# Cross-attention and expert FFN on one core: denominators carried in the left-over keys' product, no zeroing products, a transposed copy moved to VectorE, and pieces of the last half moved to earlier slots

## The chip, the cores and the metric

The kernel runs on 1 core of one Trainium2 chip. The metric is the time of one execution in microseconds (us) of the device; the time before is the median of three runs. TensorE (PE) does the matmuls, ScalarE (ACT) the exponentials and many copies, VectorE (DVE) the maxima and element-wise work, GpSimd (POOL) small side work, SyncE (SP) issues the DMAs. PEld is the weight load that goes ahead of each matmul.

## The reference, cut to what matters

```python
# x: 1 x 1024 x 128, ctx: 1 x 6404 x 96, 16 heads of 8
xn, cn = layernorm(layernorm(x)) , layernorm(ctx)
q, k, v = xn @ q_w + q_b, cn @ k_w + k_b, cn @ v_w + v_b
w = softmax(q k^T / sqrt(8))              # over the 6404 keys, per head
x = x + w v                               # heads put side by side: 128 columns
x = x + ffn(layernorm(x))                 # RMS norm, 8 experts of low rank beside a shared base,
                                          # the best 2 of them weighted by a softmax gate
```

## The kernel before, in words

Keys are taken 128 at a time: 6400 of them are 50 blocks, and 4 **left-over** keys (`NL = 4`) are handled apart, for all heads at once. The main loop runs over 32 halves `m` (16 heads, two halves of 512 queries each); a half has 25 **slots** of two key blocks. In a slot TensorE makes two score blocks (`score`, L1319, into a ring of three PSUM banks `ST`), ScalarE takes the exponential of each (L789, into the ring `probs`), and TensorE multiplies them with the values three slots later (`v_products`, L1331, four column tiles, into `AC`). Beside that TensorE makes score blocks for the row maxima of later heads (L1257), which VectorE reduces (L974). A value tile has the 8 columns of a head and a ninth of ones, so that its ninth row sums the probabilities: the softmax **denominator**.

Finished sums of heads 0 to 14 go to memory (`y_parts`) and come back in half 30 as `y_num` (120 rows: 15 heads of 8, 1024 queries) and `y_den` (15 rows). The sums of head 15 are still in `AC` at the end.

All that does not fit in a slot's main work is set by hand into slots by `beside(m, slot)`: in half 30 the transposes of the left-over probabilities (`left_transpose`, L1342, slots 21 to 24, two a slot), in half 31 the joining of the output. There is an output tile for each of eight groups `a` of 128 queries, four to a half `hf`, three or one to a PSUM bank (`y_tile`). `y_product(a, 0)` adds the left-over keys: weights `left_pt` (64 rows: 16 heads by 4 keys), moving operand `v_left` (64 rows by 144 columns: 128 values, 16 denominators). Before it, the first tile of a bank zeroes the whole bank by a product with rows of `q_max` that hold zeros (L1357). `y_product(a, 1)` adds `y_num` (L1362) and, by a second product, `y_den` (L1364). `y_last(hf)` adds head 15 (L1372). Then VectorE divides, adds to x and normalises (`attention_out`, `second_norm`, L1033 to L885), TensorE transposes the result (`norm_transposes`, L1392) and makes the gate's logits (`logits`, L1383); ScalarE's exponential of these is `gate_exp(0)` (L796).

The transposes of half 30 lie in PSUM (`MX`). ScalarE copies them to `left_pt` in one instruction of 64 x 1024 (L780), which stands in its queue ahead of the exponentials of half 31, slot 0. Each engine works its instructions off in the written order and waits on semaphores: what stands behind a waiting instruction waits too. After half 31 TensorE goes on with the FFN.

Of the kernel before, what the change touches and what calls it, by code (L numbers as in the profile page):

```python
# [24 lines left out]
def xattn_ffn(nc, x, ctx_in, q_w, q_b, k_w, k_b, v_w, v_b, ln_g, ln_b, tln_g, tln_b,  # L25
# [9 lines left out]
    H = 16  # L35
# [43 lines left out]
    LEFT_AT = 20  # L79
    GATE_AT = 24  # L80
    HA = TA // 2
# [69 lines left out]
    with ctx:  # L151
# [20 lines left out]
        left_max = sb("left_max", [128, TA, H])  # L172
        v_left = sb("v_left", [H * NL, H * YW])
        ident = sb("ident", [128, 128])
# [18 lines left out]
        y_num = space2[:, 0:2 * T].rearrange("p (i t) -> p i t", i=2)  # L193
        y_den = space2[0:H - 1, 2 * T:4 * T].rearrange("p (i t) -> p i t", i=2)
        la_sb = space2[:, 0:2 * T].rearrange("p (m t) -> p m t", m=2)
# [53 lines left out]
        left_p = op0_w[:, 0:TA * H * NL].rearrange("p (a n) -> p a n", a=TA)  # L249
        left_pt = op0_w[0:H * NL, 512:512 + T]  # L250
        tmp = op0_w[:, 1536:1536 + T].rearrange("p (a d) -> p a d", a=TA)
# [239 lines left out]
        def _(pool):  # L491
# [42 lines left out]
            pool.sem_inc(S["masks_ready"], 1)  # L534
            step(g.memset(minus_half[:, :], -0.5))
            for c in range(2):
                step(g.tensor_tensor(sum_sel[:, c, :], ident[:, 32 * c:32 * c + YW],
                                     ident[:, 64 + 32 * c:64 + 32 * c + YW], ALU.add))
# [93 lines left out]
        def _(act):  # L632
# [135 lines left out]
            def half(m):  # L768

                for i in range(SL):  # L770
# [4 lines left out]
                    if m == HALVES - 2 and i == LEFT_AT:  # L775
                        act.wait_ge(S["lz_ready"], 1)
                        s.activation(left_p, left_scores[:, :, :], ACT.Exp).then_inc(S["lp_ready"], 1)
                    if m == HALVES - 1 and i == 0:
                        act.wait_ge(S["lpt_ps"], 1)
                        s.activation(left_pt.rearrange("n (g p c) -> n g p c", g=2, p=128),  # L780
                                     MX[0:H * NL, 0:2, :].rearrange("n g (c p) -> n g p c", p=128),
                                     ACT.Copy).then_inc(S["lpt_ready"], 1)
                    if m == HALVES - 1 and i == GATE_AT:
# [71 lines left out]
        def _(dve):  # L855
# [92 lines left out]
            def left_keys(st):  # L948
# [8 lines left out]
                elif st == 2:  # L957
                    dve.wait_ge(S["lv_ps"], 1)
                    v.tensor_tensor(v_left[:, 0:D].rearrange("p (h d) -> p h d", h=H),
                                    MX[0:H * NL, 1, 0:D].rearrange("p (h d) -> p h d", h=H),  # L960
                                    left_mask[:, :].unsqueeze(2).to_broadcast([H * NL, H, DH]), ALU.mult)
                    v.tensor_copy(v_left[:, D:D + 1], left_mask[:, H - 1:H])
                    v.tensor_copy(v_left[:, D + 1:D + H], left_mask[:, 0:H - 1]).then_inc(S["lv_ready"], 1)
                elif st == 3:
                    dve.wait_ge(S["ls_copied"], 1)
                    v.tensor_reduce(left_max[:, :, :], left_scores[:, :, :].rearrange("p a (h n) -> p a h n", n=NL),
                                    axis=AX.X, op=ALU.max).then_inc(S["ls_ready"], 1)
# [53 lines left out]
            v.tensor_tensor(y_num[0:D - DH, 0, :], y_num[0:D - DH, 0, :], y_num[0:D - DH, 1, :], ALU.add)  # L1021
            v.tensor_tensor(y_den[:, 0, :], y_den[:, 0, :], y_den[:, 1, :], ALU.add).then_inc(S["y_sum"], 1)
            dve.wait_ge(vh_ready, H)
# [142 lines left out]
        def _(pe):  # L1166
# [179 lines left out]
            def y_product(a, part):  # L1346

                q = slice(a * 128, (a + 1) * 128)
                if a == 0 and part == 0:
                    pe.wait_ge(S["lpt_ready"], 1)  # L1350
                if a == 0 and part == 1:
                    pe.wait_ge(S["y_sum"], 1)
                if part == 0:
                    if a % HA % 3 == 0:

                        w = min(3, HA - a % HA) * H * YW
                        p.matmul(y_tile(a, 0, w), q_max[1][0:QR, 0:128], k_op[1][0:QR, 0:w],  # L1357
                                 start=True, stop=False, skip_group_check=True)
                    p.matmul(y_tile(a, 0, H * YW), left_pt[:, q], v_left[:, :],
                             start=False, stop=False, skip_group_check=True)  # L1360
                else:
                    p.matmul(y_tile(a, 0, D), y_num[0:D - DH, 0, q], ident[0:D - DH, :],  # L1362
                             start=False, stop=False, skip_group_check=True)
                    p.matmul(y_tile(a, D + 1, D + H), y_den[:, 0, q], ident[0:H - 1, 0:H - 1],  # L1364
                             start=False, stop=False, skip_group_check=True)
# [29 lines left out]
            def beside(m, slot):  # L1395

                if m == HALVES - 2:
# [3 lines left out]
                    return  # L1401
                if 1 <= slot < 9 or 10 <= slot < 18:
                    hf, i = slot // 10, (slot - 1) % 9
                    y_product(hf * HA + i % HA, i // HA)
                if slot == 9:
                    y_last(0)
                if slot == 19:
                    norm_transposes(0)
                if slot == 21:
                    logits(0)  # L1410
# [184 lines left out]
```

## Time and profile before

| | us |
|---|---|
| median of three runs | 1128.55 (1129.92, 1125.98, 1128.55) |
| the profiled execution's own time | 1127.15 |
| its span, from first to last instruction | 1125.4 |
| PE busy in the span | 1076.6 (96%) |
| ACT busy | 951.9 (85%) |
| DVE busy | 1017.1 (90%) |
| POOL busy | 105.3 (9%) |

The shares are means over stages. The change touches the last of the 32 halves, from 1000.74 us (its first score) to 1037.99 us (the end of its last exponential), and the FFN follows up to the span's end. In that half a slot's length is the distance from one first score to the next; in the timeline below these are the rows of L1319.

### The profile page before, as it was taken

The numbers are of one execution on the slowest core, as the hardware profiler recorded it, in microseconds if no ns is written. First come the engines' busy times: TensorE is split into PE (matmuls) and PEld (weight loads), VectorE is DVE, ScalarE is ACT, GpSimd is POOL, SyncE is SP. The second block draws the span as 40 slices with busy tenths as digits, with TensorE's granted clock in tenths as the row PEclk, the third lists the DMA queues.
The fourth block names the chain that finished last, engine by engine and source line by source line (L and its number), as shares of the span: only waits on it lengthen the run. The fifth ranks groups of instructions, "written<-read, shape, count | busy, mean of one in ns | idle before, by whom it ended". The sixth has DMA issues, their size and how long they took to land.

```text
span 1125.4 us, 25611 instructions
## 1 busy us (share of the span) xinstructions
PE 1076.6 (96%) x10329; PEld 339.1 (30%) x10329; DVE 1017.1 (90%) x1129; ACT 951.9 (85%) x1769; POOL 105.3 (9%) x206
## 2 busy tenths in 40 slices
PE   3885999999999999999999999999999999999998
PEld 1441222222222222222222222222222222234466
DVE  7799999999999999999999999999999999923643
ACT  3660899999999999999999999999999999987521
POOL 6670000000000000000000000000000000000232
PEclk9897899999999999999999999999999999999999
DMA  5342015111111111111111111110102020110000
GB/s 164 123 125 75 9 35 102 34 40 34 39 35 39 34 40 34 39 35 39 34 40 34 40 34 39 28 45 26 47 18 55 18 56 6 27 23 1 0 1 19
DMA packets 50536, 46.94 MB, mean 42 GB/s; under 512 B 24883, under 2 KB 41637, under 8 KB 50291
## 3 DMA queue, kind: packets, MB, share of 16 engines
q1 hardware_dynamic: 49467, 45.25, 15.0%
q8 instruction: 81, 1.33, 0.6%
q14 instruction: 36, 0.29, 0.1%
q10 hardware_dynamic: 952, 0.07, 0.1%
HBM read 36.44 MB, written 8.45 MB: 40 GB/s over the span
## 4 chain that ended last, share of the span: by engine, by line
PE 47%; ACT 34%; DVE 14%; issue 3%; SPq 1%; DMA 1%; POOL 0%; ACTq 0%; DVEq 0%
ACT probs L789 33%; PE AC L1331 19%; PE PS L1319 12%; DVE space L974 11%; PE PS L1257 6%; PE PS L1498 2%; PE PS L1523 1%; PE PS L1511 1%; PE PS L1458 1%; SPq L414 1%; DVE bn L911 1%; DVE space L885 0%; DMA x_sb<-in_x 0%; PE PS L1481 0%; PE PS L1525 0%
## 5 line engine op out<-in xcount | busy, mean ns | idle before, releaser
L974 DVE TENSOR_REDUCE space<-PS 128x2 f32<-128x984 f32 (+1 forms) x832 | 927.9, 1182 | 19.7 <-PE PS L1257 19.6
L789 ACT ACTIVATE probs<-PS 128x512 f32<-128x512 f32 x1600 | 865.1, 597 | 45.6 <-PE PS L1319 23.3
L1331 PE MATMUL AC<-probs,v_head 128*32 128x256 f32 x6400 | 507.6, 391 | 0.0
L1257 PE MATMUL PS<-k_op,q_max 64*128 64x492 bf16 (+1 forms) x1664 | 478.4, 389 | 18.7 <-DVE space L974 17.7
L1319 PE MATMUL PS<-q_exp,k_op 64*128 64x512 bf16 x1600 | 490.2, 383 | 5.5 <-ACT probs L789 5.5
L1331 PEld LDWEIGHTS AC<-probs,v_head 128*32 128x32 f32 x6400 | 128.0, 108 | 312.0 <-ACT probs L789 285.8
L1319 PEld LDWEIGHTS PS<-q_exp,k_op 64*128 64x128 bf16 x1600 | 107.5, 102 | 340.1 <-ACT probs L789 320.0
L1257 PEld LDWEIGHTS PS<-k_op,q_max 64*128 64x128 bf16 x1664 | 99.6, 109 | 50.8 <-DVE space L974 34.8
L593 POOL TENSOR_TENSOR mparts_all<-negmax,zero 128x4 bf16<-128x4 f32 x32 | 6.4, 199 | 800.4 <-DVE negmax L984 800.4
L823 ACT ACTIVATE k_op<-k_op 128x512 f32<-128x512 f32 x16 | 10.0, 627 | 31.7 <-DVE k_op L1136 31.7
L1136 DVE TENSOR_TENSOR k_op<-PS,space 128x1024 f32<-128x1024 f32 x16 | 19.5, 1223 | 14.4 <-PE PS L1498 14.4
L1498 PE MATMUL PS<-space,b_t 128*128 128x512 f32 x64 | 29.6, 592 | 0.0
L627 POOL TENSOR_TENSOR probs<-k_op 128x512 f32<-128x512 f32 x16 | 20.3, 1268 | 34.0 <-ACT k_op L823 34.0
L1033 DVE RECIPROCAL rden<-PS 128x48 f32<-128x48 f32 (+1 forms) x4 | 1.4, 349 | 23.9 <-PE PS L1372 23.9
L664 ACT ACTIVATE space<-PS,cols 96x512 f32<-96x512 f32 (+1 forms) x13 | 9.8, 757 | 13.5 <-PE AC L1209 10.1
L1201 PE MATMUL PS<-space,kw_sb 128*128 128x512 f32 (+1 forms) x26 | 17.0, 740 | 3.3 <-ACT space L664 3.3
L709 ACT ACTIVATE v_all<-AC 128x512 f32<-128x512 f32 (+1 forms) x13 | 7.4, 568 | 12.5 <-PE AC L1209 12.5
L789 ACT ACT_TABLE_LOAD x1 | 1.3, 1283 | 18.9 <-PE PS L1319 18.9
L1523 PE MATMUL PS<-w_t,probs 128*128 128x128 f32 x128 | 16.9, 275 | 0.0
L1523 PEld LDWEIGHTS PS<-w_t,probs 128*128 128x128 f32 x128 | 16.0, 192 | 2.4 <-issue 2.4
L1498 PEld LDWEIGHTS PS<-space,b_t 128*128 128x128 f32 x64 | 11.8, 190 | 13.4 <-issue 12.7
L575 POOL TENSOR_TENSOR space<-space 128x512 bf16<-128x512 f32 (+1 forms) x13 | 14.6, 1119 | 14.1 <-ACT space L704 14.1
(190 smaller groups left out, 388.1 us busy)
## 6 DMA issues: line engine op xcount, KB each, us to landing
k_op<-k_parts SPq DMA_DIRECT2D x60, 192.0 KB
k_parts<-space SPq DMA_DIRECT2D x12, 384.0 KB, 2.9
k_op<-k_parts SPq DMA_DIRECT2D x30, 120.0 KB
q_max<-q_parts SPq DMA_DIRECT2D x64, 56.0 KB
q_exp<-q_parts SPq DMA_DIRECT2D x64, 56.0 KB
k_op<-k_parts SPq DMA_DIRECT2D x30, 96.0 KB
k_op<-k_parts SPq DMA_DIRECT2D x60, 32.0 KB
q_parts<-space SPq DMA_DIRECT2D x7, 256.0 KB, 3.2
```

Of the source, the lines that this page charges most:

```text
L414: sp.dma_start(b_nat[:, i, c, :].rearrange("p (e r) -> p e r", e=E), b[:, c * 128:(c + 1) * 128, :].rearrange("e p r -> p e r")).then_inc( ...
L575: g.tensor_tensor(k_split[c % 2][:, 2, o:o + w], k_rest[:, gi % 2, 0:w], k_split[c % 2][:, 1, o:o + w], ALU.subtract).then_inc(S["k_lo"], 1)
L627: g.tensor_tensor(act_t[:, u % 2, c, :], uv_t[:, n_h % HR, 0, :], uv_t[:, n_h % HR, 1, :], ALU.mult).then_inc(S["act_ready"], 1)
L789: s.activation(probs_n[:, (2 * i + g) % PB, :], ST[:, n % 3, :], ACT.Exp).then_inc(exp_done, 1)
L974: v.tensor_reduce(blockmax[m // 2 % 2][:, a:a + 2, kb], MU[:, n % 2 * 2:n % 2 * 2 + 2, 0:w], axis=AX.X, op=ALU.max).then_inc(mx_done, 1)
L1136: v.tensor_tensor(uv_t[:, i % HR, :, :].rearrange("p m t -> p (m t)"), SC[:, i % 2, :], base[hf][:, c, :, :].rearrange("p m t -> p (m t)") ...
L1201: p.matmul(SCB[:, 1 + gi % 2, 0:w], kw_sb[:, :], kn_t[:, gi % KNR, 0:w], start=True, stop=True).then_inc(S["k_ps"], 1)
L1257: ins = p.matmul(MU[:, n % 2 * 2 + g, 0:w], q_max[m % NQ][rows, :].rearrange("r (p c) -> r c p", c=HA)[:, 2 * i + g, :], k_op[par][rows, n ...
L1319: p.matmul(ST[:, n % 3, :], k_op[m // 2 % 2][rows, j * 128:(j + 1) * 128], q_exp[m % 2][rows, :], start=True, stop=True).then_inc(st_done, 1)
L1331: ins = p.matmul(AC[32 * q:32 * q + VW, a0:a0 + HALF // 2], v_head[m // 2 % 2][:, j, :], probs_n[:, j % PB, c0:c0 + HALF // 2], start=(i = ...
L1498: ins = p.matmul(SC[:, n_h % 2, m * HALF:(m + 1) * HALF], b_t[:, m, c * 128:(c + 1) * 128], la_slot[:, sl, m, hf * HALF:(hf + 1) * HALF], ...
L1523: p.matmul(down_tile(u, q), act_t[:, u % 2, c, q * 128:(q + 1) * 128], w_t[:, 2, c * 128:(c + 1) * 128], start=(c == 0), stop=False)
```

## The change

`v_left` and `left_pt` get 15 more rows (64 to 78). In `v_left` these rows are zero but for an identity of 15 x 15 over the denominators of heads 0 to 14, written once by GpSimd at the start of the program (a memset and a copy more in its queue, ahead of `sum_sel`). In `left_pt` they are the sums `y_den`, which VectorE's addition now writes there; `y_den` is loaded to partitions 64 to 78. So `y_product(a, 0)` is one product of 79 rows, and the product of L1364 is gone. The first tile of a bank starts with `start=True`, and the four zeroing products are gone. VectorE, not ScalarE, copies the transposes to `left_pt`, in two instructions of 64 x 512. The pieces in half 31 start at slot 0, not 1, and those of the second half of the queries follow without an empty slot: `y_last(0)` stands in slot 8 (was 9), the second group in slots 9 to 16 (was 10 to 17), `norm_transposes(0)` in slot 17 (was 19), `logits(0)` in slot 19 (was 21), `gate_exp(0)` ahead of the exponentials of slot 22 (was 24).

```diff
-    GATE_AT = 24
+    GATE_AT = 22
+    NLR = H * NL
+    NLD = NLR + H - 1
...
-        v_left = sb("v_left", [H * NL, H * YW])
+        v_left = sb("v_left", [NLD, H * YW])
...
-        y_den = space2[0:H - 1, 2 * T:4 * T].rearrange("p (i t) -> p i t", i=2)
+        y_den = space2[NLR:NLD, 2 * T:4 * T].rearrange("p (i t) -> p i t", i=2)
...
-        left_pt = op0_w[0:H * NL, 512:512 + T]
+        left_pt = op0_w[0:NLD, 512:512 + T]
...
+            step(g.memset(v_left[NLR:NLD, :], 0.0))
+            step(g.tensor_copy(v_left[NLR:NLD, D + 1:D + H], ident[NLR:NLD, NLR:NLD]))
...
-                    if m == HALVES - 1 and i == 0:
-                        act.wait_ge(S["lpt_ps"], 1)
-                        s.activation(left_pt.rearrange("n (g p c) -> n g p c", g=2, p=128),
-                                     MX[0:H * NL, 0:2, :].rearrange("n g (c p) -> n g p c", p=128),
-                                     ACT.Copy).then_inc(S["lpt_ready"], 1)
...
-            v.tensor_tensor(y_den[:, 0, :], y_den[:, 0, :], y_den[:, 1, :], ALU.add).then_inc(S["y_sum"], 1)
+            v.tensor_tensor(left_pt[NLR:NLD, :], y_den[:, 0, :], y_den[:, 1, :], ALU.add).then_inc(S["y_sum"], 1)
+            dve.wait_ge(S["lpt_ps"], 1)
+            for g in range(2):
+                v.tensor_copy(left_pt[0:NLR, g * HALF:(g + 1) * HALF].rearrange("n (p c) -> n p c", p=128),
+                              MX[0:NLR, g, :].rearrange("n (c p) -> n p c", p=128)).then_inc(S["lpt_ready"], 1)
...
-                if a == 0 and part == 0:
-                    pe.wait_ge(S["lpt_ready"], 1)
-                if a == 0 and part == 1:
-                    pe.wait_ge(S["y_sum"], 1)
                 if part == 0:
-                    if a % HA % 3 == 0:
-
-                        w = min(3, HA - a % HA) * H * YW
-                        p.matmul(y_tile(a, 0, w), q_max[1][0:QR, 0:128], k_op[1][0:QR, 0:w],
-                                 start=True, stop=False, skip_group_check=True)
+                    if a == 0:
+                        pe.wait_ge(S["y_sum"], 1)
+                        pe.wait_ge(S["lpt_ready"], 2)
                     p.matmul(y_tile(a, 0, H * YW), left_pt[:, q], v_left[:, :],
-                             start=False, stop=False, skip_group_check=True)
+                             start=(a % HA % 3 == 0), stop=False, skip_group_check=True)
                 else:
                     p.matmul(y_tile(a, 0, D), y_num[0:D - DH, 0, q], ident[0:D - DH, :],
-                             start=False, stop=False, skip_group_check=True)
-                    p.matmul(y_tile(a, D + 1, D + H), y_den[:, 0, q], ident[0:H - 1, 0:H - 1],
                              start=False, stop=False, skip_group_check=True)
...
-                if 1 <= slot < 9 or 10 <= slot < 18:
-                    hf, i = slot // 10, (slot - 1) % 9
+                if slot < 8 or 9 <= slot < 17:
+                    hf, i = slot // 9, slot % 9
                     y_product(hf * HA + i % HA, i // HA)
-                if slot == 9:
+                if slot == 8:
                     y_last(0)
+                if slot == 17:
+                    norm_transposes(0)
                 if slot == 19:
-                    norm_transposes(0)
-                if slot == 21:
                     logits(0)
```

On TensorE, in the first slots of half 31, this stands in a row before (`q_exp` and `k_op` are the operands of the scores, `PS` is PSUM; L1357 is the zeroing product, L1359 the left-over keys' product):

```order
L1319 MATMUL PS<-q_exp,k_op 128x512 [waits exp_done,q_loaded,mrow_loaded]
L1319 MATMUL PS<-q_exp,k_op 128x512 [waits exp_done]
L1331 MATMUL AC<-probs,v_head 32x256 [waits exp_done]
L1331 MATMUL AC<-probs,v_head 32x256 x3
L1319 MATMUL PS<-q_exp,k_op 128x512 [waits exp_done] x2
L1357 MATMUL PS<-k_op,q_max 128x432 [waits lpt_ready]
L1359 MATMUL PS<-v_left,k_op 128x144
L1331 MATMUL AC<-probs,v_head 32x256 [waits exp_done]
L1331 MATMUL AC<-probs,v_head 32x256 x3
```

and this after the change, where L1356 is the left-over keys' product, with the lines of the changed file:

```order
L1322 MATMUL PS<-q_exp,k_op 128x512 [waits exp_done,q_loaded,mrow_loaded]
L1322 MATMUL PS<-q_exp,k_op 128x512 [waits exp_done]
L1356 MATMUL PS<-v_left,k_op 128x144 [waits lpt_ready,y_sum]
L1334 MATMUL AC<-probs,v_head 32x256 [waits exp_done]
L1334 MATMUL AC<-probs,v_head 32x256 x3
L1322 MATMUL PS<-q_exp,k_op 128x512 [waits exp_done] x2
L1356 MATMUL PS<-v_left,k_op 128x144
L1334 MATMUL AC<-probs,v_head 32x256 [waits exp_done]
L1334 MATMUL AC<-probs,v_head 32x256 x3
```

The waiting product moved from slot 1 to slot 0, ahead of that slot's value products, and the zeroing product is gone.

On VectorE, after the last row maxima, the copies stand between the additions of the loaded sums and the division of the first output tiles (`rden`, L1036 after the change, waits `y_ps`):

```order
L1013 TENSOR_TENSOR left_scores<-left_scores,mparts_all 128x512 [waits dve_link]
L1020 TENSOR_TENSOR space2<-space2 120x1024 [waits y_loaded]
L1021 TENSOR_TENSOR k_op0<-space2 15x1024
L1024 COPY k_op0<-PS 64x512 [waits lpt_ps]
L1024 COPY k_op0<-PS 64x512
L1036 RECIPROCAL rden<-PS 128x48 [waits y_ps,vh_ready]
```

Before, the same place had no copies, and the addition of 15 x 1024 wrote to `space2`:

```order
L1014 TENSOR_TENSOR left_scores<-left_scores,mparts_all 128x512 [waits dve_link]
L1021 TENSOR_TENSOR space2<-space2 120x1024 [waits y_loaded]
L1022 TENSOR_TENSOR space2<-space2 15x1024
L1033 RECIPROCAL rden<-PS 128x48 [waits y_ps,vh_ready]
L1034 TENSOR_TENSOR k_op0<-PS,rden 128x3x120 [waits dve_link]
```

VectorE's queue got the two copies, and ScalarE's lost the one of L780.

## Rows read from the trace of the kernel before

**Rows 1.** Stretches: last half, then the rest; length, each engine's busy time, clock, DMA

```profile
1000.74:1037.99 37.25, 36.37 (x342) 17.27 (x338) 7.68 (x35) 27.89 (x54) 1.04 (x1) 1.00 0.00 1
1037.99:1125.40 87.41, 83.55 (x364) 49.78 (x356) 45.61 (x105) 25.98 (x44) 23.75 (x21) 1.00 0.02 7
```

**Rows 2.** Timeline, slots 0 to 5: start, length, engine, instruction, count [idle before <-releaser]

```profile
999.83 0.41 PE L1342 MATMUL PS<-ident,k_op 128*64 128x128 f32 x2
...
1000.74 0.39 PE L1319 MATMUL PS<-q_exp,k_op 64*128 64x512 bf16 x2
1000.97 1.01 ACT L780 ACTIVATE k_op<-PS 64x1024 f32<-64x1024 f32 x1
...
1002.51 0.39 PE L1319 MATMUL PS<-q_exp,k_op 64*128 64x512 bf16 x1 [0.50 <-ACT probs L789]
...
1004.13 0.39 PE L1319 MATMUL PS<-q_exp,k_op 64*128 64x512 bf16 x2
...
1004.35 0.41 PE L1359 MATMUL PS<-v_left,k_op 64*128 64x144 f32 x2
...
1005.26 0.39 PE L1319 MATMUL PS<-q_exp,k_op 64*128 64x512 bf16 x2
...
1006.52 0.39 PE L1319 MATMUL PS<-q_exp,k_op 64*128 64x512 bf16 x1 [0.38 <-ACT probs L789]
...
1007.44 1.07 PE L1331 MATMUL AC<-probs,v_head 128*32 128x256 f32 x16
```

**Rows 3.** Timeline, slot 5, first of eight slots with the products of `y_num`, `y_den`

```profile
1008.44 0.39 PE L1319 MATMUL PS<-q_exp,k_op 64*128 64x512 bf16 x2
...
1008.76 0.49 PE L1362 MATMUL PS<-ident,space 120*128 120x128 f32 x2
...
1009.18 0.39 PE L1364 MATMUL PS<-ident,space 15*128 15x15 f32 x2
...
1009.50 0.64 PE L1331 MATMUL AC<-probs,v_head 128*32 128x256 f32 x8
...
1010.07 0.39 PE L1319 MATMUL PS<-q_exp,k_op 64*128 64x512 bf16 x2
```

**Rows 4.** Timeline, slots 9 to 14: PE's rows

```profile
1014.96 0.39 PE L1319 MATMUL PS<-q_exp,k_op 64*128 64x512 bf16 x2
...
1016.84 0.39 PE L1319 MATMUL PS<-q_exp,k_op 64*128 64x512 bf16 x2
...
1017.16 0.35 PE L1357 MATMUL PS<-k_op,q_max 8*128 8x432 bf16 x1
...
1017.44 0.51 PE L1359 MATMUL PS<-v_left,k_op 64*128 64x144 f32 x2
...
1017.88 0.64 PE L1331 MATMUL AC<-probs,v_head 128*32 128x256 f32 x8
...
1018.45 0.39 PE L1319 MATMUL PS<-q_exp,k_op 64*128 64x512 bf16 x2
...
1022.21 0.39 PE L1319 MATMUL PS<-q_exp,k_op 64*128 64x512 bf16 x2
```

**Rows 5.** Timeline: ACT's pace in half 30, slot 18, the last exponentials

```profile
984.75 10.01 ACT L789 ACTIVATE probs<-PS 128x512 f32<-128x512 f32 x19
...
1028.73 0.39 PE L1319 MATMUL PS<-q_exp,k_op 64*128 64x512 bf16 x2
...
1036.88 1.11 ACT L789 ACTIVATE probs<-PS 128x512 f32<-128x512 f32 x2
```

**Rows 6.** Timeline, DVE: the normalised output of the first tiles; a PSUM read of 512

```profile
1022.42 1.12 DVE L885 TENSOR_SCALAR v_all<-x_sb,mvx,rx 128x128 f32<-128x128 f32 x4
...
1078.55 0.69 DVE L1109 TENSOR_TENSOR space<-PS,space 128x512 f32<-128x512 f32 x1 [2.21 <-PE PS L1511]
```

**Rows 7.** Timeline, POOL: its first wait after the constants

```profile
19.27 1.45 POOL L547 TENSOR_SCALAR space<-space,stat 128x96 f32<-128x96 f32 x2 [3.38 <-DVEq L931]
```

More of the change, by code:

```diff
@@ L958, in left_keys @@
                     dve.wait_ge(S["lv_ps"], 1)
-                    v.tensor_tensor(v_left[:, 0:D].rearrange("p (h d) -> p h d", h=H),
+                    v.tensor_tensor(v_left[0:NLR, 0:D].rearrange("p (h d) -> p h d", h=H),
                                     MX[0:H * NL, 1, 0:D].rearrange("p (h d) -> p h d", h=H),
                                     left_mask[:, :].unsqueeze(2).to_broadcast([H * NL, H, DH]), ALU.mult)
-                    v.tensor_copy(v_left[:, D:D + 1], left_mask[:, H - 1:H])
-                    v.tensor_copy(v_left[:, D + 1:D + H], left_mask[:, 0:H - 1]).then_inc(S["lv_ready"], 1)
+                    v.tensor_copy(v_left[0:NLR, D:D + 1], left_mask[:, H - 1:H])
+                    v.tensor_copy(v_left[0:NLR, D + 1:D + H], left_mask[:, 0:H - 1]).then_inc(S["lv_ready"], 1)
                 elif st == 3:
```

## The prediction

> **What bounds the kernel now.** I read the busy times by stretch first, then the timeline of the last half slot by slot, then single rows for prices. In the last half TensorE is busy 36.37 of 37.25 us and ScalarE 27.89, at a granted clock of 1.00, the 2.4 GHz level; in the rest TensorE is busy 83.55 of 87.41 us [rows 1]. So the last half is TensorE's, and so is what follows: I let the FFN start earlier by what the half gains and keep its 87.41 us. Within the half two kinds of slot must be told apart. A slot with nothing beside it costs TensorE 0.32 us for the two scores (1008.44 to 1008.76) and 0.57 for the value products (1009.50 to 1010.07) [rows 3], 0.89 in all; ScalarE needs 10.01 / 19 = 0.527 us for an exponential where it never waits [rows 5], 1.05 a slot. Empty slots thus go at ScalarE's pace, slots with a piece of more than 0.16 us at TensorE's. Only in the latter does a removed product shorten anything.
>
> **Prices of the pieces before.** In slot 5 the product of `y_num` takes 0.42 us (1008.76 to 1009.18) and that of `y_den` 0.32 (to 1009.50); the slot takes 1.63 [rows 3]. Eight slots are like it. The slot of `y_last` takes 1.88 (1014.96 to 1016.84), and the four slots with left-over keys from there 5.37 together (to 1022.21) [rows 4]. Of these, slot 10 shows a zeroing product of 0.28 (1017.16 to 1017.44) and a left-over product of 0.44 (to 1017.88); slot 11, without zeroing, takes 1.13 less a rounding (its neighbour of slot 2 runs from 1004.13 to 1005.26 [rows 2]), so the left-over product costs only 1.13 - 0.89 = 0.24 there.
>
> **Why 0.24 in one slot and 0.44 in the next.** In slot 2 the product starts at 1004.35, 0.22 after the first score, while `y_num`'s starts 0.32 after it [rows 2, 3]. Scores and left-over product both use 64 rows of the array; the second score lies on the other half of the rows. After a zeroing product (8 rows) this is lost and the price is 0.44 [rows 4]. The changed product has 79 rows. The nearest row is the one of `y_num` with 120 rows, 0.42, or the exposed 0.44 of the same 144 columns. I take 0.44, so a changed slot with left-over keys costs 0.32 + 0.44 + 0.57 = 1.33, and lower bound 1.13. The removed zeroing is thus paid for: four slots cost 5.37 before and 4 x 1.33 = 5.32 now.
> The Trainium skill, TensorEngine Tiling (Array Packing), section Tiling Modes, says that different tiles of one mode run weight loads and matmuls in parallel, and that a change of the mode drains the engine. That speaks against this change, since 79 rows no longer fit a half of the array; by that rule the slot is 1.33, without it 1.13. The rows agree as far as they go: 0.22 after the first score for 64 rows, 0.32 for 120.
>
> **The removed product of `y_den`.** Eight products of 0.32 go, from slots that TensorE sets. A slot with `y_num` alone is 0.32 + 0.42 + 0.57 = 1.31, above ScalarE's 1.05, so all of it counts: 8 x 0.32 = 2.56 us.
>
> **The copy.** ScalarE's copy of 1.01 us starts at 1000.97 and delays the exponentials of slot 0, so that the second score of slot 1 waits until 1002.51 [rows 2]. It goes. In its place TensorE itself waits in slot 0 for two VectorE copies, and the value products of slot 0 and all later scores are queued behind that wait. The transposes end at 999.83 + 0.41 = 1000.24 [rows 2]; VectorE is free (7.68 us busy in the half [rows 1]). The trace has no such copy. The nearest row, a VectorE read of 512 PSUM columns, takes 0.69 [rows 6], the ScalarE copy of 1024 columns with the same stride 1.01 [rows 2]. I take 2 x 0.69 and bound it by 1.01 in all and by twice 0.69 each, for a stride that might cost. So the product starts at about 1001.65 (estimate from these rows), and slot 1 at 1001.65 + 0.44 + 0.57 = 1002.66. ScalarE does slot 0's exponentials meanwhile and is not what is late.
>
> **The sum, slot by slot.** Slots 1 and 2 at 1.33 put slot 3 at 1005.32, against 1005.26 before [rows 2]. From there the second score of slot 4 came 1.26 later (1006.52), released by slot 3's exponentials; that stays, 1006.58. Then 0.32, `y_num` 0.42 and two groups of value products, 1.00 (1007.44 to 1008.44 [rows 2, 3]): slot 5 at 1008.32, against 1008.44, and one `y_num` product is already done. Now three slots of 1.31, `y_last` 1.88, four of 1.33 and four of 1.31: 3.93 + 1.88 + 5.32 + 5.24 = 16.37, so slot 17 starts at 1024.69. Before, slot 18 started at 1028.73 and the last exponential ended at 1036.88 + 1.11 = 1037.99 [rows 5], 9.26 later. Slots 17 to 24 now hold the same pieces (transposes, logits, gate) as slots 18 to 24 then, and one empty slot more, at ScalarE's 1.05. End: 1024.69 + 9.26 + 1.05 = 1035.00, a gain of **3.0 us**. That empty slot is where moving up gives something back: a slot saved at TensorE's pace returns at ScalarE's. Bounds 0.89 and 1.11 (the last pair [rows 5]): +0.2 and -0.1.
>
> **At nothing.** The output tiles of the first half are normalised by 1022.42 + 1.12 = 1023.54 [rows 6], 8.58 after `y_last`'s slot began; now that slot begins at 1008.32 + 3.93 = 1012.25, so they are ready at 1020.8 and the transposes of slot 17 ask at 1025.0: 4.2 us of cover. VectorE's copies end long before the first division. GpSimd's two new steps at the start lie ahead of a wait of 3.38 us [rows 7], which covers their few tenths. The gate's exponential two slots earlier lets VectorE reach the second half's division sooner, but after 1037.99 TensorE works almost without a gap [rows 1], so I count nothing.
>
> **Against which time.** The profiled execution took 1127.15 us, 1.4 below the median of the three runs, 1128.55; the middle of these four times is 1127.85. Less 3.0 that gives 1124.15, 1125.55 and 1124.85. I take the middle one, 1124.8.
>
> **Rivals.**
> 1. The 79-row product still starts beside the second score, in 0.24 us: eight times 0.20 less, gain 4.6, 1123.2. For it: rows of slot 2; against: the 120-row product never does. 15%.
> 2. VectorE's strided read is slow, 1.38 a copy: slot 0 ends 1.38 later, gain 1.6, 1126.2. Against: ScalarE reads the same pattern at no visible extra cost. 14%.
> 3. Slower: the same wait at slot 0, as TensorE's head of queue. Each us that the pair of copies takes beyond 1.38 moves every later slot by one. The gain is gone at a pair of 4.4 us, 0.3% is lost at 7.8; a pair of 8 us would give 1127.85 - 3.0 + 6.6 = 1131.5. No row of VectorE is near it. 4%.
> 4. The change saves TensorE time but the half is paced by exponentials: 50 at 0.527 take 26.4 us from 1001, which would end at 1027.4, far ahead of TensorE's 1035. So it isn't; but if more slots fall back to ScalarE's pace than I count, the gain is about 2, 1125.8, within the bound. 7%.
>
> **How the numbers follow.** My forecast has 60%: gain 2.6 to 3.5. 0.3% of the time, about what a measurement here can tell from no change, is 3.4 us, and so the forecast lies just below that line. Of its 60% I give 22 to faster, 37 to the same, 1 to slower; rival 1 gives 14 to faster; rivals 2 and 4 give 2 to faster, 18 to the same, 1 to slower; rival 3 gives 3 to slower, 1 to the same; 1 is rival 1's for the same. Together 0.38, 0.57, 0.05. Range: gains from 5.0 to 1.5 around 1127.85, widened by 1 us at either end for the spread of the runs before (1125.98 to 1129.92): 1121.9 to 1127.3.
>
> **What would show it.** In the changed profile: the left-over product starting 0.32 after a first score and its slot taking 1.33 (rival 1: 0.22 and 1.13); slots with `y_num` 1.31; two VectorE copies of 0.69 after 1000.24 and TensorE's wait in slot 0 until 1001.65; slot 17 at 1024.7 and the last exponential ending at 1035.0; 87.4 us from there to the end. The forecast is wrong if the rest is not 87.4, if the copies exceed 1.38 together, or if slot 17 waits for the normalised tiles.

## The result, and the profile after

The changed kernel takes 1120.97 us, the median of 10 runs (1119.22 to 1124.7); the kernel before, beside it, 1127.43 (10 runs, 1124.62 to 1129.92). The ratio is 0.9948, with a 95% interval of 0.9934 to 0.9962: about 0.5% faster. The forecast was 1124.8 with a range down to 1121.9, so the time lies below it. The changed kernel's profiled execution took 1120.79 us, with a span of 1118.9 against 1125.4.

Where the 6.5 us between the spans lie is read by cutting both at two points: the first score of half 31, and the first FFN product (L1458 before, L1453 after).

| | before | after | difference |
|---|---|---|---|
| start to first score of half 31 | 1000.74 | 997.44 | 3.30 |
| that score to the first FFN product | 37.90 | 34.72 | 3.18 |
| from there to the end | 86.76 | 86.74 | 0.02 |

The last half, where all of the forecast gain was, gave 3.18. As much came from ahead of it, where nothing was expected. First the half. These are the stretches of the changed kernel that answer to [rows 1], with the same columns:

```profile
997.44:1031.46 34.02, 33.45 (x322) 14.59 (x318) 10.19 (x43) 27.26 (x53) 1.65 (x2) 1.00 0.00 1
1031.46:1118.90 87.44, 83.60 (x364) 49.83 (x356) 43.94 (x98) 25.98 (x44) 23.14 (x20) 1.00 0.02 7
```

From the first score to the last exponential's end it is 34.02 (37.25 before); TensorE is still busy nearly throughout, and the rest is the same 87.4. The timeline of the first slots, which answers to [rows 2]:

```profile
996.98 1.28 DVE L1024 COPY k_op<-PS 64x512 f32<-64x512 f32 x2 [7.82 <-PE PS L1345]
...
997.44 0.39 PE L1322 MATMUL PS<-q_exp,k_op 64*128 64x512 bf16 x2
...
998.40 0.48 PE L1356 MATMUL PS<-v_left,k_op 79*128 79x144 f32 x2 [0.57 <-DVE k_op L1024]
...
999.39 0.39 PE L1322 MATMUL PS<-q_exp,k_op 64*128 64x512 bf16 x2
...
999.71 0.51 PE L1356 MATMUL PS<-v_left,k_op 79*128 79x144 f32 x2
...
1000.72 0.39 PE L1322 MATMUL PS<-q_exp,k_op 64*128 64x512 bf16 x2
```

The two copies take 1.28 together, TensorE waits 0.57 for them in slot 0, the 79-row product starts 0.32 after the first score, and its slot takes 1000.72 - 999.39 = 1.33. Slots with `y_num` and that of `y_last`, which answer to [rows 3, 4]:

```profile
1004.93 0.39 PE L1322 MATMUL PS<-q_exp,k_op 64*128 64x512 bf16 x2
1005.25 0.49 PE L1359 MATMUL PS<-ident,space 120*128 120x128 f32 x2
1005.67 0.64 PE L1334 MATMUL AC<-probs,v_head 128*32 128x256 f32 x8
1006.24 0.39 PE L1322 MATMUL PS<-q_exp,k_op 64*128 64x512 bf16 x2
...
1008.86 0.39 PE L1322 MATMUL PS<-q_exp,k_op 64*128 64x512 bf16 x2
...
1010.74 0.39 PE L1322 MATMUL PS<-q_exp,k_op 64*128 64x512 bf16 x2
```

They take 1.31 and 1.88. The later rows answer to [rows 5, 6]:

```profile
1016.31 1.11 DVE L884 TENSOR_SCALAR v_all<-x_sb,mvx,rx 128x128 f32<-128x128 f32 x4
...
1021.31 0.39 PE L1322 MATMUL PS<-q_exp,k_op 64*128 64x512 bf16 x2
...
1021.63 0.66 PE L1387 MATMUL PS<-ident,v_all 128*128 128x128 f32 x4
...
1028.33 3.13 ACT L788 ACTIVATE probs<-PS 128x512 f32<-128x512 f32 x6
...
1032.16 1.98 PE L1453 MATMUL PS<-v_all,w_t 128*128 128x512 f32 x4
```

Slot 17 starts at 1021.31, the normalised tiles it asks for at 1021.63 have been there since 1017.42, and the last exponential ends at 1031.46.

Ahead of the half one stretch differs plainly. Before:

```profile
40.00:60.00 20.00, 18.67 (x88) 9.70 (x88) 14.66 (x14) 14.62 (x31) 14.08 (x16) 0.83 0.27 83
```

and after:

```profile
40.00:60.00 20.00, 18.10 (x102) 9.93 (x102) 16.86 (x16) 16.29 (x34) 16.67 (x20) 1.00 0.33 106
```

Before, TensorE's granted clock averages 0.83 of full speed here: 1.2 GHz for a part of it. It did 88 products and the changed kernel 102. Both show 0.50 from 100 to 120 us. From the same step of GpSimd near 190 us (L593 before, at 193.93; L597 after, at 190.83) to the first score of half 31 both need nearly the same (806.81 and 806.61), so all but 0.2 of this difference arises in the first part of the program. The question for the runs was whether the change brings it.

### The profile page after: what moved, and what is told of

Same layout as the page of the kernel before. It is cut to its first block, busy times and chain, and to the rows that moved or that the text cites. A ratio compares the mean times of both kernels' runs of the same rounds, so it can differ in the third digit from the quotient of the medians.

```text
span 1118.9 us, 25575 instructions
## 1 busy us (share of the span) xinstructions
PE 1070.9 (96%) x10309; PEld 335.4 (30%) x10309; DVE 1018.7 (91%) x1131; ACT 951.2 (85%) x1768; POOL 105.8 (9%) x208
## 3 DMA queue, kind: packets, MB, share of 16 engines
q8 instruction: 81, 1.33, 0.6%
## 4 chain that ended last, share of the span: by engine, by line
PE 45%; ACT 37%; DVE 14%; issue 3%; DMA 0%; POOL 0%; ACTq 0%; DVEq 0%
ACT probs L788 37%; PE AC L1334 18%; DVE space L973 11%; PE PS L1322 11%; PE PS L1260 6%; PE PS L1493 2%; PE PS L1518 1%; PE PS L1506 1%; PE PS L1453 1%; DVE bn L910 1%; DVE space L884 0%; DMA x_sb<-in_x 0%; PE PS L1476 0%; PE PS L1520 0%; PE PS L1356 0%
## 5 line engine op out<-in xcount | busy, mean ns | idle before, releaser
L597 POOL TENSOR_TENSOR mparts_all<-negmax,zero 128x4 bf16<-128x4 f32 x32 | 6.4, 199 | 799.3 <-DVE negmax L983 799.3
L1175 PE MATMUL PS<-ident,space 128*128 128x128 f32 x8 | 2.5, 445 | 14.2 <-DVE space L884 14.2
```

## The experiments

"The half" is the time from the first score of half 31 to the first FFN product: 37.90 before, 34.72 changed. Each ratio is taken against runs of the kernel before made beside it on the same chip. There are five such groups on four chips, with medians from 1124.99 to 1125.78, against the 1127.43 of the first comparison. Single runs of one kernel differ by several us.

**The constants alone, twice.** The kernel before with 15 more rows in `v_left` and GpSimd's two steps at the start; the product still uses 64 rows.

```diff
+            step(g.memset(v_left[NLR:NLD, :], 0.0))
+            step(g.tensor_copy(v_left[NLR:NLD, D + 1:D + H], ident[NLR:NLD, NLR:NLD]))
...
-                    p.matmul(y_tile(a, 0, H * YW), left_pt[:, q], v_left[:, :],
+                    p.matmul(y_tile(a, 0, H * YW), left_pt[:, q], v_left[0:NLR, :],
```

> The kernel before, with only GpSimd's two new steps at the start (15 more rows of v_left, set but not used). The changed kernel reached the last half 3.30 us earlier (997.44 against 1000.74), though nothing but these steps differs ahead of it. Theory A, the two steps move the start of the program so that TensorE's clock no longer falls to 1.2 GHz between 41 and 48 us: about 1127.4 - 3 = 1124.4 here, clock 1.00 in the stretch 40 to 60 us. Theory B, the fall comes and goes from run to run whatever the two steps do: 1127.4 within 1, single runs spread as those of before, from 1124.6 to 1129.9.

> The kernel before with GpSimd's two new steps, once more. All runs so far, less the last half and the rest, give the time ahead of the last half: 999.1 us in 48 newer runs of before, 999.0 in 12 of this kernel, 998.2 in 19 of the changed kernel. If the 0.9 us are real and due to the start of the program: about 998.2 here (1124.6 in all). If they are chance, or due to something else: as before (1125.4 within 0.6).

Measured: 1125.39, ratio 0.9991 [0.9979, 1.0004], and again 1124.60, 0.9988 [0.9978, 0.9998]; both halves 37.90. The constants don't bring 3.3 us. The second interval doesn't reach 1 either: what they bring is about 1 us.

**The constants late.** The changed kernel with the two steps behind GpSimd's work on the keys, near 82 us.

```diff
-            step(g.memset(v_left[NLR:NLD, :], 0.0))
-            step(g.tensor_copy(v_left[NLR:NLD, D + 1:D + H], ident[NLR:NLD, NLR:NLD]))
...
+            pool.wait_ge(S["k_lo"], NB)
+            step(g.memset(v_left[NLR:NLD, :], 0.0))
+            step(g.tensor_copy(v_left[NLR:NLD, D + 1:D + H], ident[NLR:NLD, NLR:NLD]))
```

> The changed kernel, with GpSimd's two new steps moved from the start to behind the key projections (about 90 us), where GpSimd waits. Theory A: the start is that of before again, and about 3 us of the gain go: 1124.2. Theory B: 1121.0 within 1, as the changed kernel. The last half stays 3.2 us shorter in both: 34.7 us from its first score to the first FFN product, against 37.9.

Measured: 1122.58, 0.9967 [0.9954, 0.9979], half 34.72: 2.8 below the median of the kernel before beside it, 3.7 by the ratio. That is about the half's 3.18.

**A pause filled at 38 us.** TensorE pauses about 2 us there for GpSimd's L547. Two idle products (their results are not used) go into it, in the kernel before and in the changed one; and the changed kernel runs once more as it is.

```diff
+                if st == 3:
+                    for _ in range(2):
+                        p.matmul(PS[:, 3, :], kw_sb[:, :], kn_t[:, 2, :], start=True, stop=True)
```

> The kernel before, with two products more, 128x512 in fp32 into a free bank, in TensorE's pause of 2.07 us at 37.95 us (while it waits for GpSimd's normalised context); 2 x 0.86 us, which the pause covers at full clock. If that pause lets the clock fall: clock 1.00 in the stretch 40 to 60 us, and 1127.4 - 2.5 to 3 = 1124.4 to 1124.9. If the pause has no part in it: 1127.4 or up to 1.7 more.

> The changed kernel with the same two products in the same pause (1.85 us there). If the pause lets the clock fall in some runs: the runs at 1124.2 and 1124.7 go, median 1120.5 to 1121. If not: 1121 to 1122.7 and the same spread.

> The changed kernel once more, against new runs of the kernel before. Theory C (the last half gains 3.2 to 3.6 us whatever the clock does at the start, and the first comparison held 2 to 3 us more because its runs of before had more half-clocked time early): ratio 0.9969, a difference of 3.5 us, and at an equal mean clock 3.4 to 3.6. Rival D (the change itself is worth 6 us, in a place not yet found): 0.9948 again.

Measured: 1124.64, 0.9993 [0.998, 1.0005]; 1121.57, 0.9966 [0.9952, 0.998]; and for the changed kernel 1120.64, 0.996 [0.9946, 0.9974], a gain of 4.35 over 1124.99, with an interval that holds the values of both theories. The filled kernel before has a clock of 1.00 from 40 to 60 in its profile, and reaches its last half at 997.42, like the changed kernel (997.44). But its median is not resolved from that of the kernel before: the fall there is a matter of the single execution, and not worth 3 us in the median.

**The old slots.** The changed products in the slots of before.

```diff
-    GATE_AT = 22
+    GATE_AT = 24
...
-                if slot < 8 or 9 <= slot < 17:
-                    hf, i = slot // 9, slot % 9
+                if 1 <= slot < 9 or 10 <= slot < 18:
+                    hf, i = slot // 10, (slot - 1) % 9
```

> The changed kernel with its pieces back in the old slots (first product in slot 1, second group in 10 to 17, transposes 19, logits 21, gate 24). Theory C1: moving up gives back at ScalarE's pace what it saves, and costs TensorE's wait of 0.64 us for the copies, which slot 0's own work covers with the old slots: 0.6 us faster than the changed kernel, 34.1 us from the last half's first score to the first FFN product (34.72 changed, 37.90 before). Rival: moving up is a part of the gain, 1 us slower (35.8).

Measured: half 34.30, 1120.49, 0.9952 [0.9935, 0.9968]. Moving the pieces up costs 0.42 in the half: with the pieces from slot 1, TensorE has no wait for the copies. So the gain doesn't come from the earlier slots. It comes from the products that are gone and from the copy on VectorE; no run moves the copy alone.

**Waiting for the first copy only, and spreading.** Groups 0 to 2 need only the first copy. The second kernel also deals the later pieces out with empty slots between.

```diff
-                        pe.wait_ge(S["lpt_ready"], 2)
+                        pe.wait_ge(S["lpt_ready"], 1)
+                    if a == 3:
+                        pe.wait_ge(S["lpt_ready"], 2)
```

```diff
-                if slot < 8 or 9 <= slot < 17:
-                    hf, i = slot // 9, slot % 9
-                    y_product(hf * HA + i % HA, i // HA)
+                if slot < 8:
+                    y_product(slot % HA, slot // HA)
+                second = {9: 0, 10: 1, 12: 2, 13: 3, 15: 4, 20: 5, 22: 6, 24: 7}
+                if slot in second:
+                    y_product(HA + second[slot] % HA, second[slot] // HA)
```

> The changed kernel, where the first product waits for the first copy alone (the tiles a = 0 to 2 lie in the PSUM bank of which that copy reads) and a = 3 for the second. If TensorE's wait in slot 0 counts one for one: 0.64 us less, 34.1 us for the last half, a ratio to before about 0.9963. If ScalarE's exponentials pace these slots: 34.7.

> As e8_first_copy, and the second group spread over slots 9 to 24 (9, 10, 12, 13, 15, 20, 22, 24; transposes 16, logits 18, gate 21), so that slots without a piece stand between slots with one. A pair then costs TensorE 1.32 + 0.89 = 2.21 us and ScalarE 2.10, so the empty slots should no longer run at ScalarE's 1.05 but at 0.89: theory C2 gives up to 1.4 us more, 32.7 us for the last half. If the ring of three score banks is too short to even that out: 34.1, as e8.

Measured: half 34.13, 1121.09, 0.9958 [0.9942, 0.9974], so the 0.57 of waiting counts one for one; and half 34.72 where 32.7 was expected, 0.59 more than without spreading; 1120.95, 0.9957 [0.9943, 0.9972]. In TensorE's timeline of the spread kernel one sees why:

```profile
1013.12 0.39 PE L1322 MATMUL PS<-q_exp,k_op 64*128 64x512 bf16 x2
1013.44 0.64 PE L1334 MATMUL AC<-probs,v_head 128*32 128x256 f32 x8
1014.01 0.63 PE L1322 MATMUL PS<-q_exp,k_op 64*128 64x512 bf16 x2
1014.57 0.51 PE L1358 MATMUL PS<-v_left,k_op 79*128 79x144 f32 x2
```

After an empty slot of 0.89 the two scores take 0.56 and not 0.32. The second score starts at 1014.25, as ScalarE ends an exponential at 1014.20: TensorE is ahead of the exponentials by then, and the score ring of three banks lets it run ahead no further. What the empty slot saved is given back in the next.

**No zeroing products alone.** The kernel before with `start=True` in the first tile of a bank.

```diff
-                        p.matmul(y_tile(a, 0, w), q_max[1][0:QR, 0:128], k_op[1][0:QR, 0:w],
-                                 start=True, stop=False, skip_group_check=True)
                     p.matmul(y_tile(a, 0, H * YW), left_pt[:, q], v_left[:, :],
-                             start=False, stop=False, skip_group_check=True)
+                             start=(a % HA % 3 == 0), stop=False, skip_group_check=True)
```

> The kernel before without its four zeroing products (the first tile of a bank starts by itself), the left-over product still of 64 rows and apart from the denominators. By the row of slot 2 each left-over product then starts beside the second score and its slot takes 1.13 us: the second group 4 x 1.13 = 4.52 against 5.37, the first group 0.65 less: 36.4 us from the last half's first score to the first FFN product (37.90 before). If the price of 0.24 in slot 2 came from something else than the rows of the array: slots of 1.33, 37.7.

Measured: half 35.98, 1124.08, 0.9984 [0.9972, 0.9996]. This part alone takes 1.92 off. With 64 rows the left-over product stays cheap, here 0.22 after the first score:

```profile
1002.43 0.39 PE L1319 MATMUL PS<-q_exp,k_op 64*128 64x512 bf16 x2
1002.65 0.40 PE L1354 MATMUL PS<-v_left,k_op 64*128 64x144 f32 x2
1002.99 0.64 PE L1331 MATMUL AC<-probs,v_head 128*32 128x256 f32 x8
1003.56 0.39 PE L1319 MATMUL PS<-q_exp,k_op 64*128 64x512 bf16 x2
```

The slot takes 1.13 against 1.33 with 79 rows.

**One product alone, and the copies twice.** The first: the kernel before with the 79-row product in place of two, its zeroing and ScalarE's copy kept; the early constants come with it. The second: the changed kernel with both copies made once more into unused memory ahead of the real ones. Its companion issues eight idle products while TensorE waits for them.

```diff
-                    p.matmul(y_tile(a, D + 1, D + H), y_den[:, 0, q], ident[0:H - 1, 0:H - 1],
-                             start=False, stop=False, skip_group_check=True)
```

```diff
+            for g in range(2):
+                v.tensor_copy(op0_w[0:NLR, 1536 + g * HALF:1536 + (g + 1) * HALF].rearrange("n (p c) -> n p c", p=128),
+                              MX[0:NLR, g, :].rearrange("n (c p) -> n p c", p=128))
...
+                        for _ in range(8):
+                            p.matmul(PS[:, 3, :], k_op[1][0:KR, 0:128], q_exp[1][0:KR, :], start=True, stop=True)
```

> The kernel before with the denominators in the left-over product (79 rows) and nothing else: zeroing products, ScalarE's copy and slots as before. Eight products of 0.32 less, four slots at 1.33 that were 1.13 (the two of each group without a zeroing product): -2.56 + 0.80 = -1.76, 36.1 us. If 79 rows cost no more than 64: -2.56, 35.3.

> The changed kernel, with VectorE's two copies done twice (the first pair to a place that is written over later). The pair took 1.28 us; TensorE's wait in slot 0 should grow by as much, and every later slot with it: 34.72 + 1.3 = 36.0 us. If the slots behind take up a part of it: less.

> The kernel with both copies of the transposed left-over probabilities made twice (its product waited 1.77 us in slot 0, the clock then showed half speed from about 1002 to 1012 us, and the half took 40.0), now with eight products of 64x512 into an unused bank issued in that wait. Theory A, the pause itself drops the clock: the granted clock stays at 1.00 from 1000 to 1012, the half takes 36.0 to 36.3 (34.72 and the wait's extra 1.2 to 1.4), the median about 1122.3. Theory B, the clock falls there for the whole of what the half does, whatever fills the pause: half 39.5 to 40.5, median about 1124.5 again.

Measured: 1121.81, 0.9969 [0.9955, 0.9982], with a half of 38.44 in its profile; 1124.51, 0.9989 [0.9975, 1.0004], half 40.00; filled, 1122.23, 0.9976 [0.9965, 0.9987], half 35.93. The stretches (columns as in [rows 1]) of the first show the clock at 1.2 GHz, behind a pause of 0.49 in slot 1:

```profile
1004.00:1011.00 7.00, 7.00 (x39) 2.75 (x37) 0.00 (x0) 3.88 (x8) 0.00 (x0) 0.51 0.00 0
```

and of the second, with a wait of 1.77 in slot 0:

```profile
1000.00:1005.00 5.00, 4.16 (x27) 1.67 (x28) 0.69 (x2) 1.95 (x5) 0.00 (x0) 0.74 0.01 2
1005.00:1010.00 5.00, 5.00 (x33) 2.03 (x32) 0.00 (x0) 3.02 (x6) 0.00 (x0) 0.50 0.00 0
1010.00:1015.00 5.00, 5.00 (x40) 1.91 (x36) 0.00 (x0) 2.63 (x5) 0.00 (x0) 0.73 0.02 3
```

and with the same wait filled:

```profile
1000.00:1005.00 5.00, 5.00 (x44) 2.09 (x40) 0.00 (x0) 3.92 (x9) 0.00 (x0) 1.00 0.00 0
1005.00:1010.00 5.00, 5.00 (x54) 2.05 (x53) 0.00 (x0) 3.75 (x8) 0.00 (x0) 1.00 0.01 3
```

So the longer wait costs 35.93 - 34.72 = 1.21 itself, close to 1.77 - 0.57, and the clock behind it another 40.00 - 35.93 = 4.07 in that execution. Of the twelve runs with the longer wait four took less than 1122.5 and five more than 1127, while all twelve filled ones took less than 1125: the fall seems to come in a part of the executions only.

In the one-product run the fall lies in the first group of products. The second group, slots 10 to 17, runs at a clock of 1.00:

```profile
1017.43 0.39 PE L1323 MATMUL PS<-q_exp,k_op 64*128 64x512 bf16 x2
...
1028.45 0.39 PE L1323 MATMUL PS<-q_exp,k_op 64*128 64x512 bf16 x2
```

These slots take 11.02, against 1028.73 - 1016.84 = 11.89 before [rows 4, 5]: 0.87 less, half of the 1.76 that was expected for both groups. The first group, and with it the whole part, is not priced by this profile.

**The changed kernel and the one before, their pauses in the half filled.** Three idle products each, in slot 0 and in slot 1.

```diff
+                        for _ in range(3):
+                            p.matmul(PS[:, 3, :], k_op[1][0:KR, 0:128], q_exp[1][0:KR, :], start=True, stop=True)
```

> The changed kernel with three products of 64x512 into an unused bank in the wait of slot 0 (0.57 us). If the clock falls behind that wait in part of its runs: the half 34.7 to 34.9 in every profile, the median about 0.3 to 0.5 us below the 1120.6 to 1121.0 of the changed kernel. If it never falls there: the same half and the same median.

> The kernel before with three products of 64x512 into an unused bank in slot 1, ahead of the second score, where TensorE pauses. If the clock falls behind that pause in part of its runs, and that is the unexplained 1 us: the half 37.9 to 38.1, the median about 1 us below the kernel before of the same chip (1124.4 against 1125.4). If it does not: the same median, or up to 0.2 us more.

Measured: 1122.12, 0.9963 [0.9949, 0.9977], half 34.77; 1125.27, 1.0001 [0.9991, 1.0011], half 37.91. Nothing is gained by either, so falls of the clock within the half are no part of the difference of these two kernels.

**GpSimd's memsets of `v_head` moved.** What the early constants change shows in VectorE's first 20 us. The kernel before, GpSimd and then VectorE:

```profile
12.33 1.55 POOL L552 MEMSET v_head<- 128x1600 f32 x1 [0.24 <-POOL sum_sel L537]
...
14.21 1.44 POOL L552 MEMSET v_head<- 128x1600 f32 x1
```

```profile
11.40 4.32 DVE L885 TENSOR_SCALAR space<-x_sb,mvx,rx 128x128 f32<-128x128 f32 x8
...
14.46 1.27 DVE L921 BATCH_NORM_STATS2 bnl<-ctx_left 4x6 f32<-4x96 f32 x1
```

The first line covers eight instructions that normalise x, 0.34 each where nothing holds them. The eighth of them by itself:

```profile
14.20 1.53 DVE L885 TENSOR_SCALAR space<-x_sb,mvx,rx 128x128 f32<-128x128 f32 x1
```

It stands beside the second memset and ends at 15.73, 0.08 after it (15.65). Two others end in the same way behind the first memset. The statistic of 4 x 96 shows 1.27 only because it is queued behind the eighth: it ends with it, at 15.73. In the second run of the changed kernel the two new steps push the memsets back:

```profile
12.88 1.53 POOL L556 MEMSET v_head<- 128x1600 f32 x1 [0.24 <-POOL sum_sel L541]
...
14.74 1.43 POOL L556 MEMSET v_head<- 128x1600 f32 x1
...
18.27 1.46 POOL L551 TENSOR_SCALAR space<-space,stat 128x96 f32<-128x96 f32 x2 [1.86 <-DVEq L930]
```

```profile
11.41 3.14 DVE L884 TENSOR_SCALAR space<-x_sb,mvx,rx 128x128 f32<-128x128 f32 x8
...
14.48 0.23 DVE L920 BATCH_NORM_STATS2 bnl<-ctx_left 4x6 f32<-4x96 f32 x1
```

Now only the last two normalising instructions are held, by the first memset, and all eight are over (14.55) when the second begins. The statistic takes 0.23, and GpSimd's first step on the context starts at 18.27 (19.27 in [rows 7]). Of the 12 profiles with the early constants up to here ten start it at 18.27 to 18.54; the five without have 19.27 to 19.61. The two exceptions, at 19.78, are the first profile of the changed kernel and the run that waits for the first copy only: there x was normalised 0.27 later, and the eighth instruction fell beside the second memset again. It is a matter of hundredths: in the run with the copies made twice x came 0.30 later, and the eighth just got past. Three kernels move the memsets to about 80 to 83 us:

```diff
-            for i in range(2):
-                step(g.memset(v_head[i][:, :, :], 0.0))
-                step(g.memset(v_head[i][:, :, DH:DH + 1], 1.0))
...
+            for i in range(2):
+                step(g.memset(v_head[i][:, :, :], 0.0))
+                step(g.memset(v_head[i][:, :, DH:DH + 1], 1.0))
             pool.wait_ge(S["v_ready"], NB)
```

> The kernel before with GpSimd's clearing of v_head (two memsets of 128x1600 and two of 128x50, 3.4 us, at 12.33 to 15.9 us) moved behind its work on the keys, to about 82 us, where it waits 12 us for nothing else. Theory C, VectorE is held while these memsets run: its normalising of x takes 3.1 us (4.32 before), the 4x96 statistic 0.23 (1.27), GpSimd's first step on the context starts at 18.3 or earlier (19.27), and the median lies 0.7 to 1.2 us below the kernel before of the same chip. Theory D, it is not the memsets: 4.3, 1.27, 19.3 and the same median.

> The changed kernel with the same memsets moved. Theory C: the start is as in most profiles of the changed kernel (first step at 18.3), and never as late as the 19.78 of its first profile; the half 34.72; median 1120.4 to 1121.0, so the gain over the kernel before is 4.2 to 4.7 and over the run with the memsets moved alone 3.2. Theory D: the same as the changed kernel, first step at 18.3 or 19.8.

> The changed kernel with the memsets moved and the first product waiting for the first of the two copies alone, the second from group 3 on: first step at 18.3, the half 34.13, median 0.6 below the run before it, 1119.8 to 1120.4: the best version.

The kernel before without these memsets, VectorE's timeline:

```profile
11.41 2.14 DVE L884 TENSOR_SCALAR space<-x_sb,mvx,rx 128x128 f32<-128x128 f32 x8
...
13.46 0.24 DVE L920 BATCH_NORM_STATS2 bnl<-ctx_left 4x6 f32<-4x96 f32 x1
```

The same instructions take 2.14 (less than was expected) and 0.24, and the first step on the context starts at 17.13: the memsets are the cause. It reaches TensorE in the pause at 38 us, which ends on GpSimd's work: at 40.02 before, at 38.82 in the second run of the changed kernel and at 37.56 here:

```profile
40.02 0.64 PE L1193 MATMUL PS<-ident,space 128*96 128x128 f32 x4 [2.07 <-POOL space L547]
```

```profile
38.82 0.64 PE L1196 MATMUL PS<-ident,space 128*96 128x128 f32 x4 [1.86 <-POOL space L551]
```

```profile
37.56 0.64 PE L1192 MATMUL PS<-ident,space 128*96 128x128 f32 x4 [2.06 <-POOL space L547]
```

In six other profiles, with a clock of 0.50 in the stretch before (from 22 to 42 us in the second run of the constants), TensorE doesn't wait for GpSimd there, so not every execution gains as much. The median is 1122.53, ratio 0.9981 [0.9969, 0.9993]: 3.25 us by the medians, 2.1 by the ratio, where 0.7 to 1.2 was expected. The changed kernel with the memsets moved: 1121.08, 0.9961 [0.9947, 0.9976], half 34.73, first step at 17.14. By the medians that is 1.45 below the run with the memsets moved alone, where 3.2 was expected, though the half is 3.17 shorter; the two intervals are too wide to settle it. With the first-copy wait: 1118.47, 0.9933 [0.9918, 0.9948], half 34.12, the lowest median here and lower than expected. Its half explains 0.6 of its 2.6 below the run beside it; the rest is not explained, and rests on 6 and 9 runs.

## Why the prediction was wrong

**In the last half its steps held**, within a few tenths. Slot 17 came 23.87 us after slot 0 (forecast 1024.69 - 1000.74 = 23.95), the last exponential ended 34.02 after it (34.26), and the half gained 3.18 for 3.0. The 79-row product costs 0.44 after both scores, so rival 1 is out; the copies take 1.28 together, so rival 2 is; the wait of rival 3 is there, 0.57 long, and counts one for one, but is priced in; a gain of 3.18 rules out rival 4's 2; the remainder is 87.44 for 87.41. So none of the prediction's three signs of being wrong came: they looked at the half and what follows, not at what is ahead of it. The cover of the normalised tiles is 4.2 us, as stated. The left-over product of 64 rows starts 0.22 after a score and its slot takes 1.13, that of 79 rows 0.32 and 1.33. The Trainium skill, TensorEngine Tiling (Array Packing), section Tiling Modes, says that tiles of one mode work in parallel and that a change of the mode drains the engine. The trace agrees: 0.22 for the rows of the scores' mode, 0.32 for more.

**The step that failed is "Against which time", and with it the term "At nothing".** The forecast was made against 1127.85, the middle of four times, widened by 1 us. Over the 127 runs of the kernel before made beside the experiments, its median is 1125.51: the four lay 2.3 too high. In the first comparison itself this doesn't show: the seven runs of the kernel before that came after the three known ones have a median of 1127.23, and against 1127.43 the change gained 6.46. There the miss lies in the 3.30 us ahead of the half, for which the prediction had nothing. Beside the same changed kernel the second comparison gave 4.35, because the kernel before was lower (1124.99) and not the changed one (1120.64). Why the kernel before was slower in the first comparison stays open. Less the half's 3.18, 1125.51 gives 1122.33; the two sets of runs of the changed kernel together (19) have a median of 1120.93, another 1.4 below.

**Of that 1.4, the early constants explain about 1.** The prediction said that GpSimd's two new steps are covered by the 3.38 us for which GpSimd waits afterwards. On GpSimd's own queue that is so. What it left out is the neighbour: they shift two memsets that hold VectorE, and VectorE releases GpSimd, for whose result TensorE pauses at 38 us. The moved memsets show that cause; its size has to be read through the spread. The constants alone gave 0.9991 and 0.9988, with intervals that reach from 2.5 us of gain to 0.5 of loss, and the constants late left a gain of 2.8 to 3.7. A part of the spread goes with the mean granted clock that each run shows. Set only beside runs of the kernel before at the same mean clock (where there are at least five of these), the constants alone lie 0.8 us lower (95% interval 0.3 to 1.3), the changed kernel 4.1 (3.4 to 4.6), the changed kernel with late constants 3.1 (2.6 to 3.5). So the late constants leave what the half gains, 3.18, and the early ones add 0.8 to 1.0: an estimate, and the remaining few tenths are not settled.

**The 3.30 us ahead of the half in the first pair of profiles** are mostly another thing: in that profile the constants did not help (first step at 19.78). There the clock stayed at 1.00 from 40 to 60 us where it had been 0.83 before, and the kernel before with its pause filled, at 1.00 too, reached its half as early (997.42). Filling the pause did not move a median beyond its interval, so this is part of the spread between executions: what the first pair of profiles shows ahead of the half is mostly chance. What decides it is not known.

A normalising instruction takes 1.53 beside the second memset and 0.34 without, and ends 0.08 behind it. Not every VectorE instruction is held so: in the second run of the changed kernel the 4 x 6 aggregate behind the statistic starts at 14.75 beside the second memset and takes 0.17, the same as without memsets. The Trainium skill, SBUF — State Buffer, section SBUF: two separate sides, says that GpSimd and VectorE, where VectorE runs in one of its modes with two ports, share a port pair that one instruction holds to its end, while the other blocks. The trace agrees in the waiting (the end at 15.73, 0.08 behind the memset's); which mode the normalising instructions run in, no row shows.

## What to carry to other kernels

Price a product on TensorE in its slot: the 64-row product beside the scores cost 0.24, and 0.44 with 79 rows. One product in place of two gives back a part of its saving where its rows end that. A step that is "covered" on its own queue may still hold a neighbour: look at what GpSimd and VectorE do at the same time, and suspect an instruction that ends with the other engine's large one. A small one that looks long may only stand behind it. A gain of 0.3% needs a reference of many runs; four times of the kernel before were 2.3 us above the median of later ones, most of the forecast gain.

## What the runs showed of the hardware that was not expected

In one profile a wait of 1.77 us of TensorE in slot 0 was followed by 1.2 GHz until past 1010 us and cost 4.07 us beside its own 1.21; the profile with the same wait filled with idle products kept 2.4 GHz. The fall also came after a pause of 0.49 us in one profile, while other profiles with the same pause ([rows 2]) show none. GpSimd's two memsets of 128 x 1600 stretched eight normalising instructions of VectorE (128 x 128) from 2.14 to 4.32 us; small statistics ran beside such a memset at their usual length. VectorE copies 64 x 512 from PSUM, with a stride, in 1.28 for two, no slower than the 0.69 of the plain read in [rows 6].
